# Two packed rows and five small products in place of five small loads: a decoder layer on 8 cores

## The chip, the cores and the metric

The kernel runs as one program on the 8 cores of one Trainium2 chip. Each core computes one batch entry of 128 tokens, and no core waits for another. The metric is the device time of the slowest core, in microseconds (us). The cores are numbered 0 to 7; 0 to 3 are on one die, 4 to 7 on the other. In the texts TensorE is PE, VectorE is DVE, ScalarE is ACT, GpSimd is POOL, and SP is the engine that issues most of the transfers.

## What is computed

The reference is a decoder layer in three residual steps, each on a layer-normed input of shape 128 x 512 per batch entry:

```python
attn = einsum('ds,td->st', w1, w2) * sparse_mask          # step 1
x = x + gelu(layernorm(x) @ attn + b2)
h = layernorm(x); n = rmsnorm(h) * ln_weight              # step 2: 32 heads of 128
x = x + h + softmax(n @ w_q.T @ (ctx @ w_k.T).T + bias, mask) @ (ctx @ w_v.T) @ w_out.T
f = layernorm(x); seg = searchsorted(starts, batch_index, side='right') - 1
idx = clip(seg - 1, 0, 2)                                 # step 3: one of 3 adapters
x = x + f @ weight.T + bias + where(seg > 0, f @ A[idx].T @ B[idx].T, 0)
```

Five of the inputs are small: the row `b2` (512 numbers), the row `bias` of the last step (512), the norm weight `ln_weight` (512), the adapter bounds `starts` (4 integers) and the batch index (1 integer, another on each core). The change is about how these five come into the core.

## The kernel before, in words

Everything is written out by hand: each engine has its own list of instructions, and semaphores tie them together. The work falls into three stages.

**Setup.** SP issues, in this order, the four pieces of `w12` (w1 and w2 of step 1, shown as `w_sb` in the profile) with `x` behind the first of them, the sparse mask, the context's tail, the last step's weight `ffn_w`, and then the stream below. ACT issues the small loads on a queue of its own: the keep mask, `b2_row`, `ffn_bias_row`, `ln_cols`, the starts and the batch index (both into `ints`), and the two adapter tensors `lora_a_sb` and `lora_b_sb`. PE multiplies w1 with w2 (L581), turns the normed x (L574), spreads the two bias rows over 128 partitions by a product with a row of ones (L595 and L596), and multiplies x with the masked `mix` (L600). Then come the adapter's product (L606, added to `ffn_w` by DVE), its centering (L611) and the turned queries. DVE works out from starts, batch index and partition number which adapter is on and multiplies `lora_a_sb` with it (L449 to L458).

**The stream.** 32 chunks of 1 MB (the four attention weights, 8 chunks each) come through a ring of 12 buffers, `weights`. SP issues a chunk as soon as PE has freed its buffer (`chunk_used`); the last two chunks come in quarters. An attention unit handles four heads with four chunks (k, q, v, o); a shorter path is taken where only the last 32 keys are kept, and the profiled execution takes it.

**The end.** After the last chunk PE finishes the last unit, and the last step's product, its norm and the store follow.

On ACT the queries are scaled with `ln_cols`, one column per block of 128 inputs (L358), after a wait for all small loads (`small_in`). In the kernel before, `ln_cols` is loaded as 128 partitions of 4 numbers, the starts as 128 copies of 4 integers, and the batch index as 128 copies of one integer.

Of the kernel before, what the change touches and what calls it, by code (L numbers as in the profile page):

```python
# [19 lines left out]
ALU = mybir.AluOpType  # L20
ACT = mybir.ActivationFunctionType
AXIS_X = mybir.AxisListType.X
# [6 lines left out]
P = 128  # L29
# [19 lines left out]
def build(nc, x, keep_mask, w12, sparse_mask, b2, stream, ctx_tail, ctx_all, bias_tail, bias_all, ln_weight,  # L49
          ffn_weight, ffn_bias, lora_a, lora_b, lora_starts, batch_index, out, lora_rank):  # L50
    S, D = x.shape
    DC = D // P
# [3 lines left out]
    RANKS = lora_a.shape[0]  # L56
    N_STARTS = lora_starts.shape[0]
    ORDER = stream_order(CHUNKS)
# [6 lines left out]
    with ExitStack() as ctx:  # L65
        def sb(name, shape, dt=F32):
            return ctx.enter_context(nc.sbuf_tensor(name, shape, dt))

        def sem(name):
            return ctx.enter_context(nc.semaphore(name))  # L70
# [12 lines left out]
        v_turned = sb("v_turned", [P, 2, full.per_chunk, P])  # L83
        g_rows, g_turned, vo_rows = sb("g_rows", [P, D]), sb("g_turned", [P, D]), sb("vo_rows", [P, D])

# [18 lines left out]
        ones_row = sb("ones_row", [1, P])  # L104
        b2_row = sb("b2_row", [1, D])
        ffn_bias_row = sb("ffn_bias_row", [1, D])
        lora_a_sb = sb("lora_a_sb", [P // 2, D])
# [3 lines left out]
        ln_cols = sb("ln_cols", [P, DC])  # L111
        ints = sb("ints", [P, N_STARTS + 3], I32)
        starts_i, batch_i = ints[:, 0:N_STARTS], ints[:, N_STARTS:N_STARTS + 1]
        rank_i, flag_i = ints[:, N_STARTS + 1:N_STARTS + 2], ints[:, N_STARTS + 2:N_STARTS + 3]

# [3 lines left out]
        def few(n=1):  # L119
            used[0] += n  # L120
            return numbers[:, used[0] - n:used[0]]
# [5 lines left out]
        any_keep, early_keep = few(), few()  # L127
        starts_f, started, batch_f = few(N_STARTS), few(N_STARTS), few()
        rank_f, second, third, wanted, n_started, lora_on = (few() for _ in range(6))
        top, row_scale = few(fast.heads), few(fast.heads)  # L130


        bank = [ctx.enter_context(nc.psum_tensor(f"bank{i}", [P, D], F32)) for i in range(8)]
        mix_ps, turn_ps, y_ps, spread_ps = bank[1:5], bank[5], bank[6], bank[7]
        lora_ps, center_ps = bank[1:5], bank[7]

# [5 lines left out]


        w12_in = [sem(f"w12_in{c}") for c in range(DC)]
        x_in, sp_in, keep_in, small_in, lora_in = sem("x_in"), sem("sp_in"), sem("keep_in"), sem("small_in"), sem("lora_in")
# [15 lines left out]
        acc_done = sem("acc_done")  # L161
        spread_done, spread_copied = sem("spread_done"), sem("spread_copied")
        lora_masked, lora_done, lora_added = sem("lora_masked"), sem("lora_done"), sem("lora_added")
        center_done, ffn_w_ready = sem("center_done"), sem("ffn_w_ready")
# [22 lines left out]
        def cols(c):  # L187
            return slice(c * P, (c + 1) * P)
# [143 lines left out]
        def _(act):  # L332
            act.dma_start(keep_u8[:], keep_mask).then_inc(keep_in, 16)
            act.dma_start(b2_row[:], b2.unsqueeze(0)).then_inc(small_in, 16)
            act.dma_start(ffn_bias_row[:], ffn_bias.unsqueeze(0)).then_inc(small_in, 16)
            act.dma_start(ln_cols[:], ln_weight).then_inc(small_in, 16)
            act.dma_start(starts_i, lora_starts.partition_broadcast(P)).then_inc(lora_in, 16)
            act.dma_start(batch_i, batch_index.partition_broadcast(P)).then_inc(lora_in, 16)
            act.dma_start(lora_a_sb[0:RANKS, :], lora_a).then_inc(lora_in, 16)
# [80 lines left out]
        def _(dve):  # L420
            steps = [0]

            def step(ins):

                steps[0] += 1
                ins.then_inc(dve_step, 1)
                dve.wait_ge(dve_step, steps[0])

            def variance(var, neg, mv):
# [22 lines left out]
            dve.tensor_scalar(started, starts_f, batch_f, None, ALU.is_le)  # L452
            dve.tensor_scalar(second, rank_f, float(lora_rank), 2.0, ALU.is_ge, ALU.add)
            step(dve.tensor_scalar(third, rank_f, float(2 * lora_rank), None, ALU.is_ge))
            dve.tensor_reduce(n_started, started, AXIS_X, ALU.add)
            step(dve.tensor_tensor(wanted, second, third, ALU.add))
# [114 lines left out]
        def _(pe):  # L571
# [20 lines left out]
            pe.wait_ge(ones_done, 2)  # L592
            pe.wait_ge(small_in, 48)
            pe.wait_ge(flag_done, 1)
# [317 lines left out]
```

## Time and profile before

| what | value |
|---|---|
| time before, median of 3 runs | 134.69 us (134.35 to 134.87) |
| profiled execution, span of the slowest core (core 7) | 133.2 us |
| spans of the eight cores in it | 129.6 to 133.2 us |
| PE busy, of the slowest core's span | 104.2 us (78%) |
| DVE, ACT, POOL busy | 41.9, 27.9, 13.8 us |
| moved by the transfers | 39.28 MB, 295 GB/s on average |
| queue of SP (q1) | 7440 packets, 38.87 MB |
| queue of ACT (q10) | 708 packets, 0.22 MB |

The profile is one execution, seen on its slowest core, with the other seven cores recorded too. A span is the time from the first to the last instruction of a core; the profiled execution's own time is its longest span, 133.2 us, and the time of a run holds about 1.5 us more. "DMA share" is the mean busy share of a core's 16 transfer engines; it can pass 1.00 where packets overlap. PEclk is the clock granted to TensorE, in shares of 2.4 GHz.

### The profile page before, as it was taken

The numbers are of one execution on the slowest core, as the hardware profiler recorded it, in microseconds if no ns is written. First come the engines' busy times: TensorE is split into PE (matmuls) and PEld (weight loads), VectorE is DVE, ScalarE is ACT, GpSimd is POOL, SyncE is SP. The second block draws the span as 40 slices with busy tenths as digits, with TensorE's granted clock in tenths as the row PEclk, the third lists the DMA queues.
The fourth block names the chain that finished last, engine by engine and source line by source line (L and its number), as shares of the span: only waits on it lengthen the run. The fifth ranks groups of instructions, "written<-read, shape, count | busy, mean of one in ns | idle before, by whom it ended". The sixth has DMA issues, their size and how long they took to land.

```text
span 133.2 us, 2347 instructions; the slowest of 8 cores (129.6 to 133.2 us)
## 1 busy us (share of the span) xinstructions
PE 104.2 (78%) x978; PEld 62.4 (47%) x978; DVE 41.9 (31%) x119; ACT 27.9 (21%) x69; POOL 13.8 (10%) x30
## 2 busy tenths in 40 slices
PE   0299999999980278697879899898846736999991
PEld 0134544343330252382727495765523603956690
DVE  0130045302968010225344414252502312040252
ACT  0320100104138000101221313233211220143320
POOL 3030000000575900000000000000000000000050
PEclk9999988859999555558999999999999998699998
DMA  2989999999999999999999999999999999993002
GB/s 74 252 254 261 324 368 325 327 352 340 337 330 354 332 345 347 352 332 340 322 345 327 332 325 349 354 325 337 345 349 335 327 354 325 257 316 143 6 0 79
DMA packets 8162, 39.28 MB, mean 295 GB/s; under 512 B 1394, under 2 KB 1778, under 8 KB 4180
## 3 DMA queue, kind: packets, MB, share of 16 engines
q1 hardware_dynamic: 7440, 38.87, 87.7%
q10 hardware_dynamic: 708, 0.22, 0.8%
q8 instruction: 9, 0.15, 0.4%
q14 instruction: 5, 0.04, 0.1%
HBM read 38.82 MB, written 0.26 MB: 294 GB/s over the span
## 4 chain that ended last, share of the span: by engine, by line
PE 60%; DMA 24%; issue 6%; DVE 6%; ACT 2%; DVEq 0%
DMA weights<-stream 20%; PE bank L581 13%; PE bank L684 10%; PE bank L719 9%; PE bank L735 5%; PE bank L574 5%; PE bank L780 5%; PE bank L600 4%; DMA w_sb<-w 4%; PE bank L611 3%; PE bank L606 3%; DVE g_rows L512 3%; ACT g_turned L383 1%; PE bank L595 1%; PE bank L596 1%
## 5 line engine op out<-in xcount | busy, mean ns | idle before, releaser
L684 PE MATMUL bank<-weights,ctx_tail_sb 128*32 128x128 f32 x512 | 20.2, 302 | 8.7 <-issue 6.9
L581 PE MATMUL bank<-w_sb 128*128 128x512 f32 x32 | 17.5, 710 | 6.0 <-DMA w_sb<-w 6.0
L684 PEld LDWEIGHTS bank<-weights,ctx_tail_sb 128*32 128x32 f32 x512 | 15.4, 120 | 13.8 <-issue 11.9
L581 PEld LDWEIGHTS bank<-w_sb 128*128 128x128 f32 x32 | 7.1, 229 | 14.7 <-issue 8.7
L719 PE MATMUL bank<-weights,k_turned 128*32 128x512 f32 x64 | 10.0, 681 | 3.5 <-DMA weights<-stream 3.5
L780 PE MATMUL bank<-g_turned,q_turned 128*128 128x128 f32 x64 | 10.0, 306 | 2.1 <-ACT g_turned L383 2.1
L735 PE MATMUL bank<-prob_turned,vo_rows 128*128 128x128 f32 x64 | 11.1, 306 | 0.0
L719 PE MATMUL bank<-weights,v_turned 128*32 128x128 f32 (+1 forms) x112 | 9.4, 415 | 1.4 <-DMA weights<-stream 1.4
L780 PEld LDWEIGHTS bank<-g_turned,q_turned 128*128 128x128 f32 x64 | 8.9, 215 | 3.0 <-ACT g_turned L383 1.8
L324 POOL TENSOR_TENSOR x_lo<-x_turned,x_hi 128x256 fp32r<-128x256 f32 x2 | 1.5, 734 | 80.9 <-ACT x_hi L416 80.9
L735 PEld LDWEIGHTS bank<-prob_turned,vo_rows 128*128 128x128 f32 x64 | 9.1, 208 | 1.5 <-issue 1.2
L512 DVE COPY g_rows<-bank 128x512 f32<-128x512 f32 x8 | 5.5, 692 | 13.0 <-PE bank L719 13.0
L529 DVE TENSOR_TENSOR score<-bank,bias_tail_sb 128x128 f32<-128x128 f32 x8 | 2.3, 292 | 23.0 <-PE bank L780 23.0
L574 PE MATMUL bank<-ident,g_rows 128*128 128x128 f32 x32 | 6.2, 323 | 3.7 <-DVE g_rows L512 3.7
L383 ACT COPY g_turned<-bank 128x512 f32<-128x512 f32 x8 | 4.7, 586 | 18.8 <-PE bank L574 18.8
L385 ACT ACTIVATE score<-score 128x128 f32<-128x128 f32 x8 | 2.5, 310 | 20.6 <-DVE score L533 20.6
L574 PEld LDWEIGHTS bank<-ident,g_rows 128*128 128x128 f32 x32 | 3.9, 159 | 5.7 <-DVE g_rows L512 5.7
L496 DVE COPY k_rows<-bank 128x128 f32<-128x128 f32 x8 | 2.3, 290 | 12.1 <-PE bank L684 12.1
L600 PE MATMUL bank<-sp_mask,x_turned 128*128 128x512 f32 x8 | 5.5, 856 | 0.0
L266 POOL TENSOR_TENSOR numbers<-numbers 128x1 f32<-128x1 f32 x4 | 2.2, 555 | 31.6 <-DVE numbers L431 31.1
L317 POOL TENSOR_TENSOR ffn_w_lo<-ffn_w,ffn_w_hi 128x512 fp32r<-128x512 f32 x4 | 4.9, 1269 | 1.6 <-ACT ffn_w_hi L363 1.6
L574 PEld LDWEIGHTS bank<-ident,k_rows 128*128 128x128 f32 x8 | 1.2, 150 | 7.8 <-DVE k_rows L496 5.3
(103 smaller groups left out, 105.7 us busy)
## 6 DMA issues: line engine op xcount, KB each, us to landing
weights<-stream SPq DMA_DIRECT2D x30, 1024.0 KB, 23.2
w_sb<-w SPq DMA_DIRECT2D x4, 512.0 KB, 9.2
weights<-stream SPq DMA_DIRECT2D x8, 256.0 KB, 21.6
sp_mask<-sparse_mask SPq DMA_DIRECT2D x1, 1024.0 KB, 15.4
ffn_w<-ffn_weight SPq DMA_DIRECT2D x1, 1024.0 KB, 17.4
bias_tail_sb<-bias_tail SPq DMA_DIRECT2D x1, 512.0 KB, 20.4
x_rows<-x SPq DMA_DIRECT2D x1, 256.0 KB, 5.7
out<-gelu_rows SPq DMA_DIRECT2D x2, 128.0 KB, 1.8
```

The costliest lines, as they stand in the source:

```text
L317: pool.tensor_tensor(ffn_w_lo[:, c, :], ffn_w[:, c, :], f32(ffn_w_hi[:, c, :]), ALU.subtract).then_inc(ffn_w_lo_done, 1)
L383: act.copy(g_turned[:], g_turn_ps[:]).then_inc(g_turn_copied, 1)
L512: dve.tensor_copy(g_rows[:], g_ps[:]).then_inc(g_copied, 1)
L574: t = pe.transpose(dst[:, cols(c)], src[:, cols(c)], ident[:])
L581: mm = pe.matmul(mix_ps[c][:], w12_sb[:, d, 0, cols(c)], w12_sb[:, d, 1, :], start=d == 0, stop=d == DC - 1)
L600: mm = pe.matmul(y_ps[:], x_turned[:, c, :], mix[:, c, :], start=False, stop=c == DC - 1)
L606: pe.matmul(lora_ps[c][:], lora_a_sb[0:RANKS, cols(c)], lora_b_sb[0:RANKS, :], start=True, stop=True).then_inc(lora_done, 1)
L611: mm = pe.matmul(center_ps[:], mean_of[:], ffn_w[:, c, :], start=c == 0, stop=c == DC - 1)
L684: mm = pe.matmul(dst[group_rows(j), 0:P], ctx_of[:, c, :], w[:, c, j, :], start=c == 0, stop=c == DC - 1)
L719: mm = pe.matmul(dst[group_rows(j), at], rows[:, group_rows(j)], w[:, j, of_axis, :], start=True, stop=True)
L735: return pe.matmul(x2_turn_ps[c // 2][:, cols(c % 2)], vo_rows[:, cols(c)], prob_turned[:, v % plan.prob_slots, :], start=False, stop=v == ...
L780: mm = pe.matmul(s_ps[:, 0:P], q_turned[:, c, :], g_turned[:, cols(c)], start=c == 0, stop=c == DC - 1)
```

## The change

The two bias rows and the norm weight are packed on the host into one row of 1536 numbers and loaded into partition 0 of a tile (`late`) that later holds three other tiles. Starts and batch index are packed into one row of five integers and loaded into partition 0. Five products of PE with one row as input put the norm weight into four columns over 128 partitions and the number of started adapters into a fifth; DVE copies the columns out of PSUM and compares the fifth with the adapter that each partition belongs to. The core of the diff:

```diff
-        g_rows, g_turned, vo_rows = sb("g_rows", [P, D]), sb("g_turned", [P, D]), sb("vo_rows", [P, D])
+        late = sb("late", [P, 3 * D])
+        g_rows, g_turned, vo_rows = (late[:, i * D:(i + 1) * D] for i in range(3))
...
-        b2_row = sb("b2_row", [1, D])
-        ffn_bias_row = sb("ffn_bias_row", [1, D])
+        small_row = late[0:1, :]
+        b2_row, ffn_bias_row, ln_row = (small_row[:, i * D:(i + 1) * D] for i in range(3))
...
-        lora_ps, center_ps = bank[1:5], bank[7]
+        lora_ps, center_ps, columns_ps = bank[1:5], bank[7], bank[0]
...
             act.dma_start(keep_u8[:], keep_mask).then_inc(keep_in, 16)
-            act.dma_start(b2_row[:], b2.unsqueeze(0)).then_inc(small_in, 16)
-            act.dma_start(ffn_bias_row[:], ffn_bias.unsqueeze(0)).then_inc(small_in, 16)
-            act.dma_start(ln_cols[:], ln_weight).then_inc(small_in, 16)
-            act.dma_start(starts_i, lora_starts.partition_broadcast(P)).then_inc(lora_in, 16)
-            act.dma_start(batch_i, batch_index.partition_broadcast(P)).then_inc(lora_in, 16)
+            act.dma_start(small_row, small_rows).then_inc(small_in, 16)
+            act.dma_start(ints[0:1, 0:N_STARTS + 1], lora_numbers).then_inc(numbers_in, 16)
...
-            act.wait_ge(small_in, 48)
+            act.wait_ge(ln_copied, 1)
             act.wait_ge(q_turn_done, 1)
...
             dve.wait_ge(iota_done, 1)
-            dve.wait_ge(lora_in, 64)
+            dve.wait_ge(numbers_in, 16)
...
-            step(dve.tensor_tensor(lora_on, n_started, wanted, ALU.is_equal))
-            dve.tensor_scalar(lora_a_sb[0:RANKS, :], lora_a_sb[0:RANKS, :], lora_on[0:RANKS, :], None,
-                              ALU.mult).then_inc(lora_masked, 1)
...
+            dve.tensor_reduce(n_started, started, AXIS_X, ALU.add).then_inc(n_started_done, 1)
...
+            dve.wait_ge(columns_done, 1)
+            dve.tensor_copy(ln_cols[:], columns_ps[:, 0:DC]).then_inc(ln_copied, 1)
+            step(dve.tensor_scalar(lora_on, columns_ps[:, DC:DC + 1], wanted, None, ALU.is_equal))
+            dve.wait_ge(lora_in, 32)
+            dve.tensor_scalar(lora_a_sb[0:RANKS, :], lora_a_sb[0:RANKS, :], lora_on[0:RANKS, :], None,
+                              ALU.mult).then_inc(lora_masked, 1)
...
             pe.wait_ge(ones_done, 2)
-            pe.wait_ge(small_in, 48)
+            pe.wait_ge(small_in, 16)
+            for c in range(DC):
+                pe.matmul(columns_ps[:, c:c + 1], ln_row[0:1, cols(c)], ones_row[0:1, 0:1], start=True, stop=True)
+            pe.wait_ge(n_started_done, 1)
+            pe.matmul(columns_ps[:, DC:DC + 1], ones_row[0:1, :], n_started, start=True, stop=True).then_inc(columns_done, 1)
             pe.wait_ge(flag_done, 1)
```

On ACT the start of the list is its queue of loads. Before (the sizes are those of the destination, partitions x elements):

```order
L333 DMA keep_u<-keep_mask 128x128
L334 DMA b_row<-b 1x512
L335 DMA ffn_bias_row<-ffn_bias 1x512
L336 DMA ln_cols<-ln_weight 128x4
L337 DMA ints<-lora_starts 128x4
L338 DMA ints<-batch_index 128x1
L339 DMA lora_a_sb<-lora_a 48x512
L340 DMA lora_b_sb<-lora_b 48x512
```

And in the changed kernel:

```order
L336 DMA keep_u<-keep_mask 128x128
L337 DMA late<-small_rows 1x1536
L338 DMA ints<-lora_numbers 1x5
L339 DMA lora_a_sb<-lora_a 48x512
L340 DMA lora_b_sb<-lora_b 48x512
```

Three loads over 128 partitions and two single rows became two single rows, and the two adapter loads stand three places nearer to the queue's start.

On PE the place is between the product of w1 and w2 (`w_sb`) and the product of x with the masked result (`sp_mask`). Before:

```order
L581 MATMUL bank<-w_sb 128x512 x3
L595 MATMUL bank<-ffn_bias_row,ones_row 128x512 [waits flag_done,small_in,ones_done]
L596 MATMUL bank<-b_row,ones_row 128x512
L600 MATMUL bank<-sp_mask,x_turned 128x512 [waits mix_masked,x_turn_copied]
L600 MATMUL bank<-sp_mask,x_turned 128x512 [waits mix_masked] x3
L606 MATMUL bank<-lora_b_sb,lora_a_sb 128x512 [waits lora_masked]
```

And in the changed kernel, where `late` stands for the packed rows:

```order
L585 MATMUL bank<-w_sb 128x512 x3
L599 MATMUL bank<-ones_row,late 128x1 [waits small_in,ones_done]
L599 MATMUL bank<-ones_row,late 128x1 x3
L601 MATMUL bank<-numbers,ones_row 128x1 [waits n_started_done]
L603 MATMUL bank<-late,ones_row 128x512 [waits flag_done]
L604 MATMUL bank<-late,ones_row 128x512
L608 MATMUL bank<-sp_mask,x_turned 128x512 [waits mix_masked,x_turn_copied]
L608 MATMUL bank<-sp_mask,x_turned 128x512 [waits mix_masked] x3
L614 MATMUL bank<-lora_b_sb,lora_a_sb 128x512 [waits lora_masked]
```

Five one-column products now stand ahead of the two bias rows, and the wait for DVE's count of started adapters is new.

On DVE the place is around the four masking operations on `sp_mask`. Before:

```order
L456 TENSOR_TENSOR numbers<-numbers 128x1
L457 TENSOR_TENSOR numbers<-numbers 128x1 [waits dve_step]
L458 TENSOR_SCALAR lora_a_sb<-lora_a_sb,numbers 48x512 [waits dve_step]
L465 TENSOR_TENSOR sp_mask<-bank,sp_mask 128x512 [waits mix_done,sp_in]
L465 TENSOR_TENSOR sp_mask<-bank,sp_mask 128x512 [waits mix_done] x3
L469 TENSOR_TENSOR acc<-x_rows,gelu_rows 128x512 [waits gelu_done]
```

And in the changed kernel:

```order
L456 TENSOR_REDUCE numbers<-numbers 1x1
L462 TENSOR_TENSOR sp_mask<-bank,sp_mask 128x512 [waits mix_done,sp_in]
L462 TENSOR_TENSOR sp_mask<-bank,sp_mask 128x512 [waits mix_done] x3
L465 COPY ln_cols<-bank 128x4 [waits columns_done]
L466 TENSOR_SCALAR numbers<-bank,numbers 128x1
L468 TENSOR_SCALAR lora_a_sb<-lora_a_sb,numbers 48x512 [waits lora_in,dve_step]
L473 TENSOR_TENSOR acc<-x_rows,gelu_rows 128x512 [waits gelu_done]
```

The masking of the adapter moved behind the four masking operations, and a wait for PE's five products stands ahead of it.

## Rows read from the trace of the kernel before

**Rows 1.** The cores: span from first to last instruction, and mean granted clock.

```profile
core 6: 129.6 us, clock 0.887
core 7: 133.2 us, clock 0.891
```

**Rows 2.** The page of core 7, span in 40 equal slices of 3.33 us.

```profile
DMA  2989999999999999999999999999999999993002
GB/s 74 252 254 261 324 368 325 327 352 340 337 330 354 332 345 347 352 332 340 322 345 327 332 325 349 354 325 337 345 349 335 327 354 325 257 316 143 6 0 79
```

**Rows 3.** The chain that ended last, core 7: start us, us, what.

```profile
0.72 5.19 DMA w_sb<-w
...
83.47 26.80 DMA weights<-stream
```

**Rows 4.** The loads of line 240 (stream chunks), core 7: issue to landing.

```profile
DMA to landing us min/median/max: 13.4/23.2/37.1
```

**Rows 5.** Stretches of core 7: PE, PEld, DVE, ACT, POOL busy, PEclk, DMA share, GB/s.

```profile
4.00:7.00 3.00, 1.04 (x2) 0.53 (x3) 0.63 (x3) 1.28 (x1) 0.00 (x0) 1.00 0.98 240
7.00:14.00 7.00, 7.00 (x15) 3.06 (x14) 1.00 (x4) 0.81 (x1) 1.05 (x3) 1.00 0.91 263
14.00:20.00 6.00, 6.00 (x18) 2.89 (x17) 1.65 (x11) 0.59 (x1) 0.00 (x0) 0.85 1.03 350
28.00:30.00 2.00, 2.00 (x3) 0.78 (x3) 0.00 (x0) 0.00 (x0) 0.00 (x0) 0.50 1.02 348
30.00:60.00 30.00, 21.18 (x142) 11.54 (x144) 11.77 (x23) 7.15 (x13) 9.59 (x14) 0.73 1.00 342
```

**Rows 6.** The same stretches of core 5.

```profile
7.00:14.00 7.00, 7.00 (x12) 2.97 (x11) 0.94 (x4) 0.81 (x1) 1.05 (x3) 1.00 0.80 194
14.00:20.00 6.00, 6.00 (x19) 2.94 (x19) 1.65 (x11) 0.59 (x1) 0.00 (x0) 0.95 1.04 356
```

**Rows 7.** The same stretches of core 2.

```profile
7.00:14.00 7.00, 7.00 (x13) 2.88 (x13) 1.35 (x5) 0.81 (x1) 1.05 (x3) 1.00 0.97 296
14.00:20.00 6.00, 6.00 (x19) 2.85 (x18) 1.58 (x11) 0.59 (x1) 0.00 (x0) 0.92 1.03 384
```

**Rows 8.** Transfers of core 5, 7 to 14 us: packets, MB, share of 16 engines.

```profile
q1 hardware_dynamic: 405, 1.36, 77.0%
q10 hardware_dynamic: 376, 0.00, 2.9%
```

**Rows 9.** Transfers of core 7, 14 to 20 us.

```profile
q10 hardware_dynamic: 65, 0.09, 4.5%
```

**Rows 10.** Transfers of core 7, 4 to 7 us.

```profile
q10 hardware_dynamic: 69, 0.01, 2.0%
```

**Rows 11.** Issues on ACT's queue, core 7: KB each, us from issue to landing.

```profile
ln_cols<-ln_weight ACTq DMA_DIRECT2D x1, 2.0 KB
ints<-lora_starts ACTq DMA_DIRECT2D x1, 2.0 KB, 9.6
...
lora_a_sb<-lora_a ACTq DMA_DIRECT2D x1, 96.0 KB, 10.9
```

**Rows 12.** Timeline of core 7: start us, us, engine, line, operation.

```profile
14.73 0.28 PE L587 MATMUL bank<-numbers,mean_of 128*128 128x1 f32 x2
...
18.73 0.48 DVE L458 TENSOR_SCALAR lora_a_sb<-lora_a_sb,numbers 48x512 f32<-48x512 f32 x1
...
23.87 1.33 PE L595 MATMUL bank<-ffn_bias_row,ones_row 1*128 1x512 f32 x2
23.98 0.69 DVE L465 TENSOR_TENSOR sp_mask<-bank,sp_mask 128x512 f32<-128x512 f32 x1 [0.36 <-PE bank L581]
...
26.18 5.52 PE L600 MATMUL bank<-sp_mask,x_turned 128*128 128x512 f32 x8
...
31.63 3.70 PE L606 MATMUL bank<-lora_b_sb,lora_a_sb 48*128 48x512 f32 x8
```

More of the change, by code:

```diff
@@ L46, in stream_order, with build @@
     return order
-def build(nc, x, keep_mask, w12, sparse_mask, b2, stream, ctx_tail, ctx_all, bias_tail, bias_all, ln_weight,
-          ffn_weight, ffn_bias, lora_a, lora_b, lora_starts, batch_index, out, lora_rank):
+def build(nc, x, keep_mask, w12, sparse_mask, small_rows, lora_numbers, stream, ctx_tail, ctx_all, bias_tail,
+          bias_all, ffn_weight, lora_a, lora_b, out, lora_rank):
     S, D = x.shape
@@ L56, in build @@
     RANKS = lora_a.shape[0]
-    N_STARTS = lora_starts.shape[0]
+    N_STARTS = lora_numbers.shape[1] - 1
     ORDER = stream_order(CHUNKS)
@@ L112, in build @@
         ints = sb("ints", [P, N_STARTS + 3], I32)
-        starts_i, batch_i = ints[:, 0:N_STARTS], ints[:, N_STARTS:N_STARTS + 1]
+        starts_i, batch_i = ints[0:1, 0:N_STARTS], ints[0:1, N_STARTS:N_STARTS + 1]
         rank_i, flag_i = ints[:, N_STARTS + 1:N_STARTS + 2], ints[:, N_STARTS + 2:N_STARTS + 3]
@@ L127, in build @@
         any_keep, early_keep = few(), few()
-        starts_f, started, batch_f = few(N_STARTS), few(N_STARTS), few()
-        rank_f, second, third, wanted, n_started, lora_on = (few() for _ in range(6))
+        starts_f, started, batch_f, n_started = few(N_STARTS)[0:1, :], few(N_STARTS)[0:1, :], few()[0:1, :], few()[0:1, :]
+        rank_f, second, third, wanted, lora_on = (few() for _ in range(5))
         top, row_scale = few(fast.heads), few(fast.heads)
@@ L141, in build @@
         last_vo_ps, x2_ps, f_ps = (vo_ps, g_ps, g_turn_ps, s_ps), (vo_ps, g_ps), (k_ps, v_ps)
+        numbers_in = sem("numbers_in")
         w12_in = [sem(f"w12_in{c}") for c in range(DC)]
@@ L162, in build @@
         spread_done, spread_copied = sem("spread_done"), sem("spread_copied")
+        n_started_done, columns_done, ln_copied = sem("n_started_done"), sem("columns_done"), sem("ln_copied")
         lora_masked, lora_done, lora_added = sem("lora_masked"), sem("lora_done"), sem("lora_added")
@@ L451, in _ @@
             step(dve.tensor_copy(rank_f, rank_i))
-            dve.tensor_scalar(started, starts_f, batch_f, None, ALU.is_le)
             dve.tensor_scalar(second, rank_f, float(lora_rank), 2.0, ALU.is_ge, ALU.add)
-            step(dve.tensor_scalar(third, rank_f, float(2 * lora_rank), None, ALU.is_ge))
-            dve.tensor_reduce(n_started, started, AXIS_X, ALU.add)
-            step(dve.tensor_tensor(wanted, second, third, ALU.add))
-            step(dve.tensor_tensor(lora_on, n_started, wanted, ALU.is_equal))
-            dve.tensor_scalar(lora_a_sb[0:RANKS, :], lora_a_sb[0:RANKS, :], lora_on[0:RANKS, :], None,
-                              ALU.mult).then_inc(lora_masked, 1)
+            dve.tensor_scalar(third, rank_f, float(2 * lora_rank), None, ALU.is_ge)
+            step(dve.tensor_scalar(started, starts_f, batch_f, None, ALU.is_le))
+            dve.tensor_tensor(wanted, second, third, ALU.add)
+            dve.tensor_reduce(n_started, started, AXIS_X, ALU.add).then_inc(n_started_done, 1)
             dve.wait_ge(sp_in, 16)
@@ L888 @@
         "w12": np.stack([a(L0_attn_w1).reshape(DC, P, D), a(L0_attn_w2).T.reshape(DC, P, D)], axis=2).reshape(DC, P, 2 * D),
-        "sparse_mask": a(L0_attn_sparse_mask), "b2": a(L0_attn_b2),
+        "sparse_mask": a(L0_attn_sparse_mask),
         "stream": np.stack([w_of[kind][n] for kind, n in stream_order(chunks)]),
@@ L892 @@
         "bias_all": bias.transpose(1, 0, 2).reshape(P, -1),
-        "ln_weight": a(L0_xattn_ln_weight).reshape(DC, P).T,
-        "ffn_weight": chunked(a(L0_ffn_weight).T), "ffn_bias": a(L0_ffn_bias),
+        "small_rows": np.concatenate([a(L0_attn_b2), a(L0_ffn_bias), a(L0_xattn_ln_weight)])[None],
+        "ffn_weight": chunked(a(L0_ffn_weight).T),
         "lora_a": lora_a.reshape(ranks, D), "lora_b": lora_b.transpose(0, 2, 1).reshape(ranks, D),
-        "lora_starts": a(L0_ffn_lora_start_indices),
     }
@@ L901 @@
         own = {"x": x_all[b], "keep_mask": keep[b], "ctx_tail": chunked(ctx_rows[b, P - TAIL:].T),
-               "ctx_all": chunked(ctx_rows[b].T), "batch_index": np.full((1,), b, np.int32)}
+               "ctx_all": chunked(ctx_rows[b].T),
+               "lora_numbers": np.concatenate([a(L0_ffn_lora_start_indices), [b]])[None].astype(np.int32)}
         in_maps.append({**shared, **{n: np.ascontiguousarray(v) for n, v in own.items()}})
```

## The prediction

> **What bounds the kernel now.** I read the cores first: one program, but spans from 129.6 to 133.2 us [rows 1]. The metric is the slowest core, so what spreads the cores counts as much as what slows them all. Then the page's slices: the transfer engines stand at 9 tenths from the fourth slice to the 36th, up to 120 us, and what they move settles around 340 GB/s [rows 2]. PE is busy for 21.2 of the 30 us from 30 to 60 us [rows 5]; it is not the limit there. The chain of waits says the same: one step of 26.8 us, from 83.47 us on, is a wait for a chunk of the weight stream [rows 3]. The stream's loads take at least 13.4 us from issue to landing [rows 4], so a queue of requested chunks is always ahead of the engines, and a chunk lands when the bytes ahead of it have moved, not when PE frees a buffer. So: the end is the end of the stream plus a fixed tail of PE work behind it, and the stream ends when its bytes are through. Whatever costs transfer time early is paid at the end, one for one.
>
> The slices hold one thing that doesn't fit: slices 2 to 4 move only 252 to 261 GB/s with the engines nearly as busy [rows 2]. I cut that into stretches. On core 7 the share is 0.91 and the rate 263 GB/s from 7 to 14 us, 1.03 and 350 from 14 to 20 us, and 342 in the steady stream from 30 to 60 us [rows 5]. On core 5 it is worse, 0.80 and 194 GB/s, then 1.04 and 356 [rows 6]; on core 2 it is mild, 0.97 and 296, then 384 [rows 7]. What is in those 7 us and not later is ACT's queue: on core 5 its 376 packets stand beside only 405 of SP's queue, nearly one for one, although they are 2.9% of the engines' time [rows 8]; on core 7 there are 65 left between 14 and 20 us [rows 9].
>
> **The change part by part.**
>
> *Three loads over 128 partitions go.* Norm weight, starts and batch index are 128 packets each, 384 in all, of a few bytes (2.0 KB over 128 partitions is 16 bytes [rows 11]); each load also ends in semaphore writes. Two single rows of 2 KB become one row of 6 KB, and one row of five integers is added: nothing beside that. The price of the 384 isn't shown alone, so I bound it.
>
> From below: their own busy time. On core 5, where 7 to 14 us holds nothing of that queue but tiny packets, 376 cost 2.9% of 7 us, 0.20 us [rows 8].
>
> From above: the whole shortfall of the stretch against the steady rate, if the tiny packets are what holds the engines up. Steady is 342 GB/s, 4446 KB in the 13 us from 7 to 20. Core 7 moved 7 x 263 + 6 x 350 = 3941 KB [rows 5]; 505 KB are missing, 1.48 us at 342. Core 5 moved 7 x 194 + 6 x 356 = 3494 KB [rows 6], 2.78 us short. Core 2 moved 7 x 296 + 6 x 384 = 4376 KB [rows 7], 0.20 us short. The mean over the eight cores, worked out in the same way, is 1.42 us, with core 2 the least and core 5, within 0.02 us, the most.
>
> Which end? The nearest row is core 7's own next stretch: with those packets gone the share is 1.03 and the rate 350 [rows 5, 9]. That speaks for the upper end. I take 1.4 us, which is both core 7's own shortfall and the mean of all. The Trainium skill (HBM Reference, Access) says that the two cores of a pair share the memory's bandwidth when both stream. By it, part of what core 5 would win back comes out of its neighbour's fast 14 to 20 us, and the mean is the better price than 2.78; no row here isolates this.
>
> *ACT's queue.* Three issues fewer. The two adapter loads stand nearer to the front, and so fall among the first pieces of `w12`: 192 KB [rows 11] at the 240 GB/s of that time [rows 5] are at most 0.8 us by which PE's first piece could land later.
>
> *PE.* Five one-column products ahead of the bias rows. Low end: the one-column product of L587, 0.28 us for its two records [rows 12], five times 1.4 us. High end: a bias row's product, 1.33 us [rows 12], five times 6.7 us; but that one streams 512 columns, so I take 1.4. Everything of setup behind it (y, adapter, centering, queries, the first unit) moves by that. What hides it is the queue of chunks: a load needs 5.2 us from issue to landing when nothing is ahead of it [rows 3], and the stream's take 13.4 or more [rows 4], so buffers may come free about 8.2 us later before the engines run dry; 6.8 us when the stream itself is 1.4 us earlier. 1.4 + 0.8 us fit; even 6.7 alone just does. Were that cover gone, each further microsecond would be paid at the end. Cost 0.
>
> *DVE.* The wait for the adapter loads goes from ahead of the masks to behind them, and the wait for the columns is new there. Behind it stand a copy, a comparison and the 0.48 us masking of the adapter [rows 12]. The last mask ends at 24.67 us, the columns come by about 23.9 + 1.4 = 25.3 us, and PE wants the masked adapter at 31.6 us at the earliest [rows 12]; y's normalization is queued behind it and waits for PE's y, later still. Hidden by some 5 us of y's product. ACT's wait for the columns is over long before its queries come. Cost 0.
>
> **The sum.** -1.4 + 0 + 0 + 0. The profiled execution took 133.2 us as the slowest core's span, the median of the runs is 134.69, and the 1.5 us around it don't change: span 131.8, time 134.69 - 1.4 = 133.3 us. What a measurement of this kernel can tell from no change is about 0.5%, 0.67 us.
>
> **The rivals.**
>
> *The tiny packets are innocent.* The early stage is slow for another reason, and only 0.2 us come back: 134.5 us, no change. For it: from 4 to 7 us core 7 moves 240 GB/s at a share of 0.98 [rows 5] with only 69 packets of ACT's queue, 2.0% [rows 10]; something else is slow there, and it may last. Against it: in 4 to 7 us the engines are full, in 7 to 14 us they are idle for up to a fifth of the time, and that goes exactly when the packets do [rows 5, 6, 9]. The Trainium skill (DMA: Bandwidth & Descriptors, Why small descriptors are slow (HBM only)) has a fixed overhead of about 3 cycles per packet; 24 packets per engine would be some 96 cycles with one beat each, 0.11 us at that page's 850 MHz, an estimate. It is the rule behind this rival.
>
> *The slow cores get all of it.* The stretch costs core 5 2.8 us [rows 6], and if the slowest core of a run is one like that, the time falls by 2.8 us to 131.9. Against it: the profile's slowest core is core 7, and core 5 would stand well below it.
>
> *PE comes too late, slower than before.* PE's y product was already caught at a granted clock of 0.50, 1.2 GHz, from 28 to 30 us [rows 5], after the two one-row products of the biases: its 8 records took 5.52 us, against 3.70 for the adapter's 8 at full clock [rows 12]. More one-row work ahead of it could bring the low clock sooner and keep it through y, adapter and centering, 24 records at 0.46 us more each, 11.1 us less the 1.8 already paid. With the 1.4 of the products PE is 10.7 us late; past 6.8 the ring runs dry and the rest, 3.9 us, is paid: 134.69 - 1.4 + 3.9 = 137.2 us. It decides from 6.8 us of lateness on, that is if about 16 of the 24 records run at half clock. Against it: the adapter's product came right behind and ran at full clock.
>
> **How the numbers follow.** The likeliest case, 1.4 us back, 0.54, its own range 132.6 to 134.0. The large case, 131.9, 0.12. Innocent packets, 134.5, 0.22. PE too late, 0.12, most of it nearer to its threshold than to 137.2. Faster by over 0.5%: 0.66; within: 0.22; slower: 0.12. The predicted time is 133.3 us. The range reaches to the large case below, and above past the innocent packets to 135.0, where the slower case begins; about 2 in 10 are left out.
>
> **What would show it.** In the changed profile ACT's queue holds 708 - 384 and some 50 semaphore writes less, under 300 packets. From 7 to 14 us the share is near 1.0 and the rate above 310 GB/s on every core, core 5's kind included; the spread of the spans shrinks from 3.6 to about 2 us. The chain still ends in one long wait for the stream and the same PE tail. PE's bias rows start about 1.4 us later and so does the first chunk's product, with no gap in the transfers between 45 and 60 us. Wrong if the rate of 7 to 14 us stays under 280 with few packets of ACT's queue in it (first rival), or if the transfers go idle around 50 to 60 us (last rival).

## The result: slower, by the end that was taken as fixed

| kernel | median, us | range, us | executions |
|---|---|---|---|
| before | 134.78 | 134.35 to 136.57 | 4 |
| changed | 137.51 | 137.16 to 138.48 | 4 |

The ratio is 1.0209, 95% interval 1.0153 to 1.0265: 2.1% slower, above the predicted range. Single executions of either kernel reach several us higher: the ratios leave out those counted as disturbed, among them many of the kernel before with one slow core, while the medians leave out none and put the changed kernel 1.5 to 2.0% behind in the four sets that have both.

In the cores of the changed kernel's profile (time 138.48 us) two stand far above the rest, with a lower mean clock (span, mean granted clock):

```profile
core 0: 136.6 us, clock 0.868
...
core 5: 131.1 us, clock 0.892
...
core 7: 136.0 us, clock 0.859
```

**The start did what was said, in part.** On core 0's page ACT's queue is down from 708 packets to 276 (queue: packets, MB, share of 16 engines):

```profile
q10 hardware_dynamic: 276, 0.22, 0.7%
```

The stretches 7 to 14 and 14 to 20 us of the changed kernel, on core 7 (columns as in [rows 5], answering to its second and third row):

```profile
7.00:14.00 7.00, 7.00 (x21) 3.42 (x20) 1.17 (x11) 0.93 (x2) 1.05 (x3) 1.00 0.99 288
14.00:20.00 6.00, 6.00 (x15) 2.66 (x14) 1.83 (x7) 0.48 (x1) 0.00 (x0) 1.00 1.03 362
```

on core 5 [rows 6]:

```profile
7.00:14.00 7.00, 7.00 (x14) 2.80 (x14) 1.28 (x5) 0.81 (x1) 1.05 (x3) 1.00 0.95 269
14.00:20.00 6.00, 6.00 (x20) 3.08 (x19) 0.91 (x9) 0.59 (x1) 0.00 (x0) 1.00 1.05 374
```

and on core 2 [rows 7]:

```profile
7.00:14.00 7.00, 7.00 (x21) 3.48 (x20) 0.51 (x7) 0.86 (x2) 0.75 (x3) 1.00 0.96 272
14.00:20.00 6.00, 6.00 (x13) 2.54 (x12) 1.28 (x7) 0.54 (x1) 0.00 (x0) 0.87 1.04 367
```

The share is near 1.0 everywhere and the eight cores lie between 266 and 288 GB/s, where they lay between 192 and 296. The mean over the eight, from this view, goes from 247 to 277 GB/s in the first stretch and from 372 to 364 in the second: 7 x 30 - 6 x 8 = 162 KB more by 20 us, 0.5 us at 342 KB per us. Core 5 gains 7 x 75 + 6 x 18 = 633 KB, core 2 loses 7 x 24 + 6 x 17 = 270; cores 0, 3 and 7 gain too, core 4 loses, 1 and 6 stay. On core 5, 7 to 14 us, where 376 tiny packets stood [rows 8]:

```profile
q1 hardware_dynamic: 562, 1.70, 83.2%
q10 hardware_dynamic: 120, 0.18, 11.8%
```

**The end did not.** The chain that ended last, core 0 (start us, us, what; [rows 3] is its counterpart). The five new products are the lines of L599 and L601, ahead of the bias rows at 26.51:

```profile
0.72 5.38 DMA w_sb<-w
...
25.10 1.15 PE bank L599 x8
26.24 0.27 PE bank L601 x2
26.51 1.06 PE bank L603 x2
...
93.94 26.38 DMA weights<-stream
```

So the chain still has its one long wait for the stream, which ends at 120.3 us. What follows isn't what it was. PE's timeline on core 0 of the changed kernel, at the first four quarters of the last product by weights (idle time before, and its releaser, in brackets):

```profile
117.67 0.43 PE L727 MATMUL bank<-weights,v_turned 128*32 128x128 f32 x8
120.37 0.43 PE L727 MATMUL bank<-weights,v_turned 128*32 128x128 f32 x8 [2.27 <-DMA weights<-stream]
...
121.56 0.66 PE L727 MATMUL bank<-weights,v_turned 128*32 128x128 f32 x8
122.14 0.80 PE L743 MATMUL bank<-prob_turned,late 128*128 128x128 f32 x2
```

and the same place on the same core of the kernel before:

```profile
119.50 0.43 PE L719 MATMUL bank<-weights,v_turned 128*32 128x128 f32 x8 [1.25 <-DMA weights<-stream]
120.11 0.43 PE L719 MATMUL bank<-weights,v_turned 128*32 128x128 f32 x8 [0.18 <-DMA weights<-stream]
...
120.95 0.43 PE L719 MATMUL bank<-weights,v_turned 128*32 128x128 f32 x8
121.30 0.49 PE L735 MATMUL bank<-prob_turned,vo_rows 128*128 128x128 f32 x2
```

The second quarter's product starts within 0.26 us of where it started. But PE idled 2.27 us between the first and the second quarter, and from then on the same groups take 0.66 us instead of 0.43, and 0.80 instead of 0.49. From that product to the end of the span it is 16.2 us in the changed kernel (136.6 - 120.4) and 12.0 in the kernel before (132.1 - 120.1): 4.2 us more for the same work. The stretches of core 0 of the changed kernel say why (columns as in [rows 5], PEclk the third from the right):

```profile
118.00:120.00 2.00, 0.10 (x4) 0.00 (x0) 0.00 (x0) 0.28 (x2) 0.00 (x0) 1.00 0.95 316
120.00:122.00 2.00, 1.63 (x19) 0.97 (x19) 0.29 (x1) 0.27 (x1) 0.00 (x0) 0.69 0.86 326
122.00:130.00 8.00, 8.00 (x60) 4.82 (x57) 0.91 (x4) 1.44 (x5) 0.73 (x1) 0.50 0.04 14
```

and those of the kernel before, same core:

```profile
118.00:120.00 2.00, 0.68 (x20) 0.19 (x8) 0.00 (x0) 0.28 (x2) 0.00 (x0) 1.00 0.98 315
120.00:122.00 2.00, 1.89 (x29) 1.13 (x29) 0.29 (x1) 0.79 (x3) 0.00 (x0) 1.00 0.93 354
122.00:130.00 8.00, 7.20 (x80) 5.64 (x72) 3.64 (x11) 1.83 (x6) 2.03 (x3) 1.00 0.07 27
```

From 118 to 120 us PE is busy for 0.10 us, against 0.68; then TensorE's clock stands at 0.50, 1.2 GHz, through the work that nothing hides. Core 1 of the changed kernel kept its clock there, with a span of 131.9 us:

```profile
118.00:120.00 2.00, 0.51 (x20) 0.24 (x15) 0.00 (x0) 0.51 (x2) 0.00 (x0) 1.00 0.97 325
...
122.00:130.00 8.00, 6.97 (x72) 5.49 (x72) 3.64 (x11) 1.83 (x6) 2.04 (x3) 1.00 0.01 4
```

The length of the wait alone doesn't tell the two apart: core 1 waited 1.49 us ahead of the second quarter, and core 3, which is at 0.50 from 123 to 126 us like cores 0 and 7, waited 1.33. Core 1, then core 3:

```profile
119.89 0.43 PE L727 MATMUL bank<-weights,v_turned 128*32 128x128 f32 x8 [1.49 <-DMA weights<-stream]
```

```profile
119.25 0.42 PE L727 MATMUL bank<-weights,v_turned 128*32 128x128 f32 x8 [1.33 <-DMA weights<-stream]
```

The Trainium skill (TensorE: Matmul & The Clock Gate, HAM oscillation — how this bites in real kernels) describes products that lose the clock in a wait for transfers and run the next burst at half rate; the trace agrees, with 4.2 us for one such burst.

### The profile page after: what moved, and what is told of

Its sections match the earlier page's. It is cut to its first block, busy times and chain, and to the rows that moved or that the text cites. A ratio compares the mean times of both kernels' runs of the same rounds, so it can differ in the third digit from the quotient of the medians.

```text
span 136.6 us, 2366 instructions; the slowest of 8 cores (131.1 to 136.6 us)
## 1 busy us (share of the span) xinstructions
PE 108.3 (79%) x988; PEld 64.6 (47%) x988; DVE 41.9 (31%) x120; ACT 27.8 (20%) x69; POOL 13.8 (10%) x30
## 4 chain that ended last, share of the span: by engine, by line
PE 60%; DMA 23%; issue 7%; DVE 6%; ACT 2%; DVEq 0%; SPq 0%
DMA weights<-stream 19%; PE bank L585 13%; PE bank L727 9%; PE bank L692 9%; PE bank L743 5%; PE bank L578 5%; PE bank L788 5%; DMA w_sb<-w 4%; PE bank L608 4%; PE bank L619 3%; PE bank L614 3%; DVE late L516 3%; ACT late L383 1%; PE bank L664 1%; PE bank L599 1%
## 5 line engine op out<-in xcount | busy, mean ns | idle before, releaser
L727 PE MATMUL bank<-weights,v_turned 128*32 128x128 f32 (+1 forms) x112 | 11.1, 476 | 3.8 <-DMA weights<-stream 3.8
L743 PE MATMUL bank<-prob_turned,late 128*128 128x128 f32 x64 | 12.5, 329 | 0.3 <-ACT late L392 0.3
L788 PE MATMUL bank<-late,q_turned 128*128 128x128 f32 x64 | 9.8, 301 | 2.1 <-ACT late L383 2.1
L743 PEld LDWEIGHTS bank<-prob_turned,late 128*128 128x128 f32 x64 | 10.1, 225 | 2.9 <-issue 2.3
L788 PEld LDWEIGHTS bank<-late,q_turned 128*128 128x128 f32 x64 | 8.6, 208 | 3.0 <-ACT late L383 1.8
L383 ACT COPY late<-bank 128x512 f32<-128x512 f32 x8 | 4.7, 586 | 19.3 <-PE bank L578 19.3
L578 PE MATMUL bank<-ident,late 128*128 128x128 f32 x32 | 5.8, 309 | 3.5 <-DVE late L516 3.5
L516 DVE COPY late<-bank 128x512 f32<-128x512 f32 x8 | 5.5, 692 | 7.8 <-PE bank L727 7.8
L578 PEld LDWEIGHTS bank<-ident,late 128*128 128x128 f32 x32 | 3.7, 152 | 5.5 <-DVE late L516 5.5
L727 PEld LDWEIGHTS bank<-weights,v_turned 128*32 128x32 f32 x112 | 2.9, 123 | 5.9 <-issue 3.3
```

Source lines behind the costliest of these rows:

```text
L383: act.copy(g_turned[:], g_turn_ps[:]).then_inc(g_turn_copied, 1)
L516: dve.tensor_copy(g_rows[:], g_ps[:]).then_inc(g_copied, 1)
L578: t = pe.transpose(dst[:, cols(c)], src[:, cols(c)], ident[:])
L727: mm = pe.matmul(dst[group_rows(j), at], rows[:, group_rows(j)], w[:, j, of_axis, :], start=True, stop=True)
L743: return pe.matmul(x2_turn_ps[c // 2][:, cols(c % 2)], vo_rows[:, cols(c)], prob_turned[:, v % plan.prob_slots, :], start=False, stop=v == ...
L788: mm = pe.matmul(s_ps[:, 0:P], q_turned[:, c, :], g_turned[:, cols(c)], start=c == 0, stop=c == DC - 1)
```

## The experiments

The theory: the loss is PE's clock in the tail, set off by the idle time between those two quarters. The rivals: the stream itself ends later; the five products or the new waits cost the time.

**Control.** The kernel before and the changed kernel again, unedited.

> The kernel before, unchanged, as a control, so that the spans of all eight cores are seen in several executions. Theory 1 (the change makes TensorE wait longer just ahead of the last chunk, its clock falls to 1.2 GHz and the last 10 us run at half speed on one or more cores; a core that is hit has a span of 134.5 to 137 us, one that is not 129.5 to 133): hit cores are rare here, in fewer than 1 execution of 3, time 134.5 to 135. Rival (chance: the kernel before is hit as often as the changed one): a hit core in at least 2 of 3 executions, time 136.5 to 138.

> The changed kernel, unchanged, as the other control. Theory 1: a core with a span over 134.5 us in at least 3 of 4 executions, time 137 to 138; the cores that are not hit stay between 129.5 and 133. Rival (chance): the time falls back to that of the kernel before, 134.5 to 135.5.

The kernel before against itself gave 1.0059 (1.0008 to 1.0111), so a ratio within 0.6% of 1 tells nothing. In this repeat it had a core with a span of 134.0 us or more in 7 of 12 executions, more often than expected. The changed kernel had one in all 6 and gave 1.0273 (1.0202 to 1.0345), 137.71 us; in its profile cores 0, 4 and 7 are at 0.50 from 123 to 126 us.

**Half of the change each.** In the kernel before, first the spread loads taken out (constants in their place: norm weight and choice of adapter are left out), then the products put in with the loads kept (their results unused):

```diff
+            pool.memset(ln_cols[:], 1.0)
+            pool.memset(starts_i, 0)
+            pool.memset(batch_i, 0)
-            act.dma_start(ln_cols[:], ln_weight).then_inc(small_in, 16)
-            act.dma_start(starts_i, lora_starts.partition_broadcast(P)).then_inc(lora_in, 16)
-            act.dma_start(batch_i, batch_index.partition_broadcast(P)).then_inc(lora_in, 16)
```

> The kernel before without its three spread loads (norm weight, starts, batch index): GpSimd fills those tiles with constants, so the norm weight and the adapter choice are left out; everything else, TensorE's work too, is that of before. If the loads are what brings the hits (the eight streams run level and meet at their last, small pieces): hit cores as in the changed kernel, 136.5 to 138. If TensorE's five products bring them: as before, 134.5 to 135, or below by the 0.5 us that the streams gain early.

```diff
+            for c in range(DC):
+                pe.matmul(bank[0][:, c:c + 1], b2_row[0:1, cols(c)], ones_row[0:1, 0:1], start=True, stop=True)
+            pe.matmul(bank[0][:, DC:DC + 1], ones_row[0:1, :], ones_row[0:1, 0:1], start=True, stop=True)
```

> The kernel before with five one-column products added at the same place, from the bias row and the row of ones, their results unused; all loads as before. If the products bring the hits (TensorE later by 1.4 to 2 us): 136.5 to 138. If the loads do: 134.5 to 135, with the first chunk's product 1.4 us later and nothing else changed.

Without the loads the median is 136.03 us (133.3 to 137.53), and 5 of 6 executions have a core with a span of 134.0 us or more; the sixth is at 133.3. With the products alone it is 134.80, ratio 1.0016 (0.9974 to 1.0059), and 3 of 13. The kernel before beside them had 15 of 35 (135.12 and 136.14 us in its two sets). So the products cost nothing, as predicted. The higher spans come with the half that takes the loads away, though 5 of 6 against 15 of 35 is a thin count. One of its 8 cores is at 0.50 in its profile, two with the products alone: single profiles are too few to count by.

**Work in the gap.** Two products of no use ahead of each of the first two quarters, in the changed kernel and in the kernel before:

```diff
+                def fill(n):
+                    if plan is fast:
+                        for _ in range(n):
+                            pe.matmul(k_ps[:, D // 2:D], ident[:], gelu_rows[:, 0:D // 2], start=True, stop=True)
+
+                fill(2)
                 last_by_weights(0, 0)
+                fill(2)
                 last_by_weights(0, 1)
```

> The changed kernel with two products of no use ahead of each of the first two quarters of the last product by weights, where PE waits 1.3 to 2.4 us for the stream on the cores whose clock then falls. Theory (what the change lost is PE's clock in the tail behind that wait, 2.7 to 4.3 us on one to three cores of eight): PE is busy in the wait, the clock stays at 1.00 to the end on nearly every core, no more than 2 of the 40 core spans of the timed runs lie above 133.4 us, the time falls to 134.0 to 135.0. Rival (the stream itself ends later on the slowest core, and the clock is a by-product): the time stays at 137, spans of 135 to 136 remain, with a clock of 1.00 behind the last landing.

> The kernel before with the same four products of no use. Theory of the tail's clock: executions with a span above 134.0 us, 15 of 35 in the kernel before, go away; those that were not hit stay where they are or lose up to 0.3 us to the filler, 134.0 to 134.8. With both fillers at hand the comparison of the two kernels without the clock's part is e5 against e6: if the small loads' price is paid at the end as the prediction had it, e5 is 1.4 us below e6; if it is given back in the stream, they are within 0.5 us. Rival (the filler costs PE time at the end): 135.5 or more.

Both sizes were wrong: 136.43 us, 1.0105 (1.0030 to 1.0181), and 136.13 us, 1.0120 (1.0053 to 1.0187). No core of either profile is at 0.50 between 123 and 126 us. But the filler ahead of the first quarter runs 1.06 us whether PE has to wait or not, and everything behind it is later. With it the two kernels are 0.3 us apart; the changed kernel without it wasn't timed on this chip.

**The filler in the gap alone.** The first `fill(2)` left out; then also with one product instead of two.

> The changed kernel with two products of no use (1.06 us of PE) only between the first and the second quarter of the last product by weights; nothing ahead of the first. Theory of the tail's clock: the idle time there shrinks from 1.3 to 2.4 us to 0.2 to 1.3 us, the clock stays at 1.00 on nearly every core, and only cores whose second quarter came at once pay up to 0.7 us: 134.5 to 135.5, below the 136.4 with both fillers. Rival (the filler only moves the loss): 136.4 or more.

> The same with one product (0.53 us). Theory: less is paid where the quarter came at once (nothing), but the longest waits, 2.3 us, keep 1.8 us of idle time, and about one execution in two still has a core with its clock at 0.50 in the tail: 135 to 136.5, between the changed kernel and the two-product filler. Rival: no different from the changed kernel, 137 to 137.7.

> The kernel before with the filler of two products between the two quarters. Theory: its executions above a span of 134.0 us (22 of 52 so far) become rare, the others pay up to 0.7 us: 134.5 to 135.5, and within 0.5 us of the changed kernel with the same filler, since what the small loads cost is given back before the last chunks. If the prediction's 1.4 us were paid at the end, the changed kernel with the filler would be 1.4 us faster than this one.

This was another chip, on which the kernel before took 137.77 us and all 29 of its executions had a core above 134.0. There 137.47, 137.92 and 137.88 us were no different from it: 1.0002 (0.9956 to 1.0049), 0.9955 (0.9898 to 1.0011), 1.0032 (0.9984 to 1.0080). On this chip nothing about the filler is decided, and the changed kernel wasn't timed on it.

**A longer gap in the kernel before.** 229 KB that nobody uses, between the first and second quarter in the stream:

```diff
                         sp.dma_start(weights[:, n % RING, quarter],
                                      stream[n][:, quarter]).then_inc(last_in[n - len(ORDER)][c], 16)
+                        if n == len(ORDER) - 2 and c == 0:
+                            sp.dma_start(extra[:], stream[0][:, 0:448]).then_inc(extra_in, 16)
```

> The kernel before, small loads and all, with 229 KB that nobody uses put into the stream between the first and the second quarter of the next to last chunk: 0.67 us at 342 KB per us. Theory (a longer idle time of PE there drops the clock, whatever made it longer): most executions now have a core at half clock in the tail, as the changed kernel has, 137 to 138.5. Rival (the removed loads themselves, not the wait, make the difference): only the bytes are paid, 135.2 to 135.9.

142.1 us, 1.0362 (1.0270 to 1.0453), on the same chip: 4.3 us for 0.67 us of bytes. Core 7's timeline:

```profile
119.97 0.40 PE L724 MATMUL bank<-weights,v_turned 128*32 128x128 f32 x8
122.37 0.42 PE L724 MATMUL bank<-weights,v_turned 128*32 128x128 f32 x8 [2.00 <-DMA weights<-stream]
```

and its stretch behind:

```profile
126.00:134.00 8.00, 8.00 (x55) 5.57 (x55) 1.02 (x3) 1.82 (x6) 1.01 (x2) 0.50 0.04 14
```

Core 5 waited half as long, kept its clock, and ended at 133.5 us against 139.6:

```profile
121.30 0.42 PE L724 MATMUL bank<-weights,v_turned 128*32 128x128 f32 x8 [0.97 <-DMA weights<-stream]
```

```profile
126.00:134.00 8.00, 4.44 (x41) 3.98 (x40) 3.06 (x9) 1.29 (x4) 2.03 (x3) 1.00 0.10 33
```

The kernel before, with all of its tiny packets, loses its clock as the changed kernel does once the gap is long. The rival that only bytes are paid is out. Again the size of the wait alone doesn't decide: core 2 of this run waited 1.9 us and stayed at 1.00.

**What in the change brings the gap.** More bytes early on SP's queue (0.57 us of them), so that the stream is later again, on two chips; and on the second also the three spread loads put back on ACT's queue, into a tile that nobody reads, beside the changed kernel itself:

```diff
+            sp.dma_start(extra[:], stream[0][:, 0:384]).then_inc(extra_in, 16)
             sp.dma_start(sp_mask[:], sparse_mask.rearrange("(c p) t -> p c t", p=P)).then_inc(sp_in, 16)
```

```diff
             act.dma_start(ints[0:1, 0:N_STARTS + 1], lora_numbers).then_inc(numbers_in, 16)
+            act.dma_start(tiny[:, 0:4], small_rows[0, 2 * D:].rearrange("(p c) -> p c", p=P)).then_inc(tiny_in, 16)
+            act.dma_start(tiny[:, 4:8].bitcast(I32), lora_numbers[0, 0:4].partition_broadcast(P)).then_inc(tiny_in, 16)
+            act.dma_start(tiny[:, 8:9].bitcast(I32), lora_numbers[0, 4:5].partition_broadcast(P)).then_inc(tiny_in, 16)
```

> The changed kernel with one more load of 196 KB, early on SP's queue, of bytes that nobody uses: 0.57 us at 342 KB per us, so that the stream is as late on all cores as with the small loads, but as level between the cores as without them. If the change harms because the eight streams run level and their last pieces meet, nothing changes: every execution is hit, 137 to 138.5. If it harms because the stream is early against PE, the loss goes: 134.5 to 135.5, hits in no more than half of the executions. If only the bytes count, it is 0.6 us above the changed kernel.

> The changed kernel once more, beside the three variants that follow, on one chip: the measure for them. Expected 1.5 to 2.5% above the kernel before, unless the loss belongs to the chips on which it was measured first.

> The changed kernel with the three spread loads back on ACT's queue, into a tile that nobody reads; the five products and everything else stay. Theory (taking these loads away is the cause): about the kernel before again, ratio 0.995 to 1.006, and at most half of its executions have a span of 1.5% over the fastest. Rival (it is the rest of the change, the products or the new order of waits): no different from the changed kernel beside it, 1.015 to 1.03.

> The changed kernel with 196 KB more on SP's queue early, on the same chip as the changed kernel itself now. If any lateness of the stream does what the tiny packets did, 1.000 to 1.008, as on the first chip. If only the tiny packets do it: 0.6 us above the changed kernel, 1.02 to 1.035.

On the first chip the later stream gave 135.99 us, 1.0037 (0.9990 to 1.0084), where the changed kernel wasn't run beside it. On the second the changed kernel took 137.45 us, 1.0167 (1.0104 to 1.0230), the later stream 136.72, 1.0083 (1.0032 to 1.0134), but still with a core of 134.0 or more in 11 of 12 executions: lateness is at most part of it. With the spread loads back it took 136.69 us, 1.0098 (1.0055 to 1.0142), between the two kernels, and neither theory's number, with a core of 134.0 or more in 7 of 9 executions. In its profile no core is at 0.50 from 123 to 126 us, against three in the changed kernel's beside it; one profile each is thin, since another of the changed kernel, on the third chip, has none either. What is clear is that its stream is worse than in the kernel before. Core 7, 7 to 14 us:

```profile
7.00:14.00 7.00, 7.00 (x21) 3.34 (x20) 0.57 (x7) 1.46 (x3) 0.88 (x3) 1.00 0.76 222
```

The program differs in these loads alone, so they do hold the engines: the mean over the eight cores in this stretch is 238 GB/s, and 292 in the changed kernel's profile on the same chip, 7 x 54 = 378 KB or 1.1 us. From 0 to 105 us it is 318.8 and 324.1, 105 x 5.3 = 557 KB, 1.6 us, but that isn't all the packets' doing: from 20 to 30 us the mean is 299.8 against 333.5 GB/s, and there core 5 has none of ACT's queue left. What is slow there stays open. The slowest core of this profile, core 5 with 134.9 us, is at 1.00 from 123 to 128 us; it moved 317 GB/s from 0 to 105 us, where the changed kernel's core 5 moved 325, so it lost its time in the stream and not to the clock of the tail.

**The clock held, on one chip.** The filler of two products in the gap alone, beside the changed kernel on that second chip, and then all four fields on a third: kernel before or changed, with and without it.

> The changed kernel with two products of no use between the last product's first two quarters, on the same chip as the changed kernel. Theory of the tail's clock: 1.0 to 2.5 us below the changed kernel, ratio 0.995 to 1.008 to the kernel before, and no core at half clock in the tail of its profile. Rival (the clock is not what costs): as the changed kernel, 1.015 to 1.03.

> The two by two on one chip, with the kernel before as its first field: the kernel before with two products of no use between the last product's first two quarters. Theory: its executions with a span over 134.0 us go away, the others stay: 134.0 to 135.0, ratio 0.993 to 1.003.

> The changed kernel with the same filler. Theory (the change does bring transfer time, and loses more than that to the clock): below both the kernel before and the kernel before with the filler, by 0.5 to 1.4 us, 133.3 to 134.0. Rival (the filler alone makes the gain, the change brings nothing): no different from e16.

> The changed kernel without filler. Theory: 1.5 to 2.7% above the kernel before, every execution with a core whose span is over 134.0 us. Rival (the loss belongs to some chips only): within 1%.

| kernel | second chip: median, ratio to before | third chip: median, ratio to before |
|---|---|---|
| before | 134.93 | 135.27 |
| before, filler | not run | 134.85, 1.0017 (0.9985 to 1.0049) |
| changed | 137.45, 1.0167 (1.0104 to 1.0230) | 137.31, no ratio on record |
| changed, filler | 133.58, 0.9912 (0.9879 to 0.9944) | 134.51, 0.9957 (0.9919 to 0.9995) |

The filler takes 3.9 and 2.8 us off the changed kernel's median. On the third chip 4 of its 6 executions without filler have a core above 134.0, where all were expected to; the two others took 133.44 and 134.54, no more than with the filler. So on that chip the filler gains only where a core was hit. With it the changed kernel beats the kernel before on the second chip; on the third it is 0.4% below, inside the 0.6% of the control. Core 6 of the first such profile, with the filler (L824) in a gap of the length that cost core 0 its clock:

```profile
117.78 0.43 PE L727 MATMUL bank<-weights,v_turned 128*32 128x128 f32 x8
118.14 1.13 PE L824 MATMUL bank<-gelu_rows,ident 128*128 128x256 f32 x4
120.48 0.42 PE L727 MATMUL bank<-weights,v_turned 128*32 128x128 f32 x8 [1.21 <-DMA weights<-stream]
```

```profile
122.00:130.00 8.00, 7.56 (x82) 5.79 (x80) 3.46 (x11) 1.90 (x7) 2.04 (x3) 1.00 0.03 11
```

The quarter's product starts at 120.48 us, even later than core 0's 120.37; the core's span is 132.4 us instead of 136.6. Over the three chips on which both ran beside each other, 16 of 18 executions of the changed kernel have a core with a span of 134.0 us or more, and 28 of 79 of the kernel before; with this filler 1 of 19 and 0 of 12. Of the profiles, the four of the changed kernel have 9 of 32 cores at 0.50 from 123 to 126 us, the two of the kernel before 1 of 16, and the eight with a filler none of 64. What the change brings with the clock held is the filler's two fields on the third chip: medians 0.34 us apart, less than the 0.5 to 1.4 expected, ratios 0.9957 to 1.0017, 0.6% or 0.8 us, at the edge of what the control allows. The spans of all their cores say 0.5 us: their mean is 131.77 us in the kernel before (96 spans) and 131.26 in the changed one (88, without the execution of 142.57).

## Why the prediction was wrong

*"The end is the end of the stream plus a fixed tail of PE work behind it."* This is the step that failed. The wait for the stream ends where it ended (120.37 and 120.11 us on core 0), but the tail is 12.0 us at a clock of 1.00 and 16.2 us at 0.50, and whether the clock falls in PE's last waits decides which. The prediction quoted the half clock, 0.50 from 28 to 30 us [rows 5], and priced it as a rival, but looked for it in setup alone, where a later PE is hidden, and not in the tail, where nothing is. That rival's time, 137.2, is near the measured one by luck: its place is wrong (0.99 share and 338 GB/s from 45 to 60 us on core 0, no dry ring).

*The tiny packets hold the engines.* Right in kind: taken out, the share rises to 0.95 and more; put back, it falls to 0.76 on core 7 and to 0.94 or less on every core. The size was off. Of the 1.42 us of mean shortfall 0.5 came back by 20 us, since without the packets the stretch still moves only 266 to 288 GB/s: below the 310 that was named, on every core. Most of what was missing there was something else's, as the first rival had it, so the price lies between its 0.2 and the 1.4 taken. Some cores win what others lose. By the Trainium skill (HBM Reference, Specifications (TRN2), where the rule stands that the prediction names under Access) the two cores of a pair share their memory's bandwidth; this trace agrees if neighbours by number are the pairs, which no row names: from 7 to 14 us two of them together move 472 to 522 GB/s before, while single cores lie between 192 and 296, and 546 to 560 in the changed kernel.

*"Paid at the end, one for one."* Not shown, and not for 1.4 us. The mean rate of the eight cores from 0 to 20, 60, 105 and 118 us is 261.3, 313.8, 322.6 and 321.0 GB/s in three profiles with the old loads (the kernel before, its repeat, and it with the filler on the third chip), and 271.3, 316.8, 323.8 and 321.7 in four of the changed kernel: ahead by 0.6, 0.5, 0.4 and 0.2 us, one execution each. The timed executions say a little more: 0.5 us with the clock held, as above, and without filler the cores that stay below 134.0 us have a mean span of 131.2 to 131.6 us in the kernel before and 130.6 to 131.0 in the changed one, 0.5 to 0.7 us less on each of the three chips on which both ran. That is about the 0.5 us won by 20 us, and a third to a half of the 1.4 in the sum.

*PE 1.4 us, hidden; DVE and ACT nothing.* Right: 1.15 + 0.27 = 1.42 us in the chain, the bias rows start 1.2 us later on the mean of the eight cores, and products alone change nothing (1.0016). *ACT's queue under 300 packets:* 276.

*The sum.* With the tail as it was, the changed kernel does come out lower, 133.58 and 134.51 us with the filler against 133.3 forecast; that the first is so near is luck, as the gain is nearer to 0.5 us than to 1.4. The term left out, +2.8 to 3.9 us for the clock, is several times the gain. *The spread of the spans* was to shrink to about 2 us; it grew from 3.6 to 5.5 us, again by the clock.

What stays open: why the pause between the two quarters costs the clock more often without the spread loads. It is there in the kernel before too (1.25 us ahead of the first quarter on core 0, 0.18 ahead of the second), and neither lateness nor any single wait's length explains it. Long waits do come with the change: one of more than 1.5 us ahead of one of the first quarters stands on 6 of the 32 cores in the four profiles of the changed kernel, and on none of the 24 in those of the kernel before, its repeat and the products alone. Five of the six lost the clock; but four others lost it after waits of 0.9 to 1.4 us. Why the waits are longer no run shows.

## What to carry to other kernels

A tail of products behind the last transfer has two lengths, one for each clock, and what PE does in its last waits picks one: price both, and read the granted clock of the last stretches of every core, not of the slowest alone. When a change makes transfers earlier or more level, ask where PE will now idle just before work that nothing hides; there, a microsecond of useless products was worth 3 to 4 on two chips. Put where PE had nothing to wait for, they cost their own time. And a time saved early in a stream must be followed to the stream's end before it is booked.

## What was not expected of the hardware

- The clock fell to 0.50 on single cores, not dies, after waits of 0.9 to 2.4 us ahead of the tail, and on some stayed there for 8 us with PE busy throughout (122 to 130 us, 8.00 of 8.00 busy). Other waits of 1.0 to 1.9 us left it at 1.00.
- 384 packets of a few bytes beside a stream took the mean of the eight cores from 292 to 238 GB/s for 7 us, on one chip, one execution each; 376 of them were 2.9% of the engines' time by their own account, on core 5 of the kernel before.
- Chips differ by more than the change: the kernel before took 134.9 to 135.4 us on four (136.14 in a second set on one of them), and 137.77 on a fifth.
